# First scores from float32 products, projections in three float32r passes

**Profiler page.** One profiled execution on the slowest core, in us unless ns is written; L12 is line 12 of the kernel. 1 busy time (PEld: TensorE's weight loads), 2 busy tenths in 40 slices (PEclk: granted clock), 3 DMA queues, 4 the chain that ended last, 5 costly groups with the idle time before them and its releaser, 6 DMA issues.

```text
span 739.6 us, 14847 instructions
## 1 busy us (share of the span) xinstructions
PE 704.5 (95%) x5234; PEld 565.4 (76%) x5234; DVE 600.8 (81%) x1432; ACT 491.2 (66%) x828; POOL 241.9 (33%) x235
## 2 busy tenths in 40 slices
PE   7789999999999999998899998999999999999994
PEld 5455665656665666665677788999999999999994
DVE  4888998899789898985789729888888888888752
ACT  3688898878887898893421126666666666666641
POOL 7429607270445500024101211333333333333322
PEclk9999999999999999999999999999999999999997
DMA  7683555242452314000600147777777767777522
GB/s 259 193 227 107 150 157 133 76 132 55 138 147 65 76 41 129 30 1 1 199 30 1 44 167 221 208 204 204 205 204 207 202 200 199 199 200 204 166 43 28
DMA packets 78380, 100.80 MB, mean 136 GB/s; under 512 B 5744, under 2 KB 55280, under 8 KB 78320
## 3 DMA queue, kind: packets, MB, share of 16 engines
q1 hardware_dynamic: 72176, 91.65, 41.6%
q0 software_dynamic: 6144, 8.39, 6.5%
HBM read 82.20 MB, written 17.83 MB: 135 GB/s over the span
## 4 chain that ended last, share of the span: by engine, by line
PE 73%; DVE 12%; ACT 6%; issue 5%; POOL 1%; DMA 1%; SPq 1%; DVEq 0%; POOLq 0%; ACTq 0%
PE ps_t L1352 8%; PE ps_t L1442 7%; PE ps_t L1444 7%; PE ps_t L1443 7%; PE ps_u L1363 6%; PE ps_s L1335 5%; PE ps_s L1557 4%; PE ps_s L1556 4%; PE ps_s L1558 4%; ACT sp L823 3%; PE ps_m L1352 3%; PE ps_u L1444 2%; PE ps_u L1442 2%; PE ps_u L1443 2%; DVE sp L997 2%
## 5 line engine op out<-in xcount | busy, mean ns | idle before, releaser
L823 ACT ACTIVATE sp<-sp,mn 128x512 f32<-128x512 f32 x256 | 181.5, 723 | 40.1 <-DVE mn L997 39.3
L997 DVE CUSTOM_DVE_ANT_0 sp<-ps_s,am 128x512 f32<-128x512 f32 x256 | 172.0, 685 | 26.8 <-PE ps_s L1335 26.0
L1352 PEld LDWEIGHTS ps_t<-ident,sp 128*128 128x128 f32 x776 | 91.9, 141 | 54.6 <-issue 20.7
L1352 PE MATMUL ps_t<-ident,sp 128*128 128x128 f32 x776 | 117.8, 276 | 2.9 <-DVE pt L1005 1.1
L1442 PE MATMUL ps_t<-x_hi,w_hi 128*128 128x256 f32 x384 | 111.4, 290 | 0.8 <-DVE x L1105 0.5
L1444 PE MATMUL ps_t<-x_hi,w_lo 128*128 128x256 f32 x384 | 108.9, 284 | 0.0
L1443 PE MATMUL ps_t<-x_lo,w_hi 128*128 128x256 f32 x384 | 108.9, 284 | 0.0
L794 POOL DMA_INDIRECT xg<-xn_rows,idx x32 | 40.4, 1262 | 208.0 <-DVE wt L1265 203.1
L1335 PE MATMUL ps_s<-ks,qs 96*128 96x512 bf16 x256 | 97.4, 382 | 3.7 <-DMA ks<-k_parts 1.9
L963 ACT ACTIVATE gl<-ps_t 128x256 f32<-128x256 f32 x96 | 36.9, 384 | 78.1 <-PE ps_t L1444 77.1
L368 DVE TENSOR_TENSOR w_lo<-raw,w_hi 128x1024 fp32r<-128x1024 f32 x64 | 77.9, 1218 | 0.0
(11 more groups left out here) (260 smaller groups left out, 1545.9 us busy)
## 6 DMA issues: line engine op xcount, KB each, us to landing
raw<-in_WgT SPq DMA_DIRECT2D x32, 512.0 KB, 3.8
raw<-in_WuT SPq DMA_DIRECT2D x32, 512.0 KB, 3.8
wd<-in_WdT SPq DMA_DIRECT2D x32, 512.0 KB, 4.3
q_stacks<-parts SPq DMA_DIRECT2D x48, 128.0 KB
qs<-q_stacks SPq DMA_DIRECT2D x15, 384.0 KB, 4.5
mk<-in_mask SPq DMA_DIRECT2D x14, 256.0 KB, 5.8
k_parts<-parts SPq DMA_DIRECT2D x24, 128.0 KB
am<-in_adj SPq DMA_DIRECT2D x3, 1024.0 KB, 7.5
```

The costliest lines, as they stand in the source:

```text
L823: act.activation(sp[u % SP_RING][:, :], sp[u % SP_RING][:, :], ACT.Exp, bias=mn[:, u % SP_RING:u % SP_RING + 1], scale=-1.0).then_inc(s_ex ...
L997: dve.tensor_tensor_reduce(sp[u % SP_RING][:, :], ps_s[u % 3][:, :], am[b % 2][:, qt, :], 1.0, LARGEST, ALU.add, ALU.min, mn[:, u % SP_RIN ...
L1352: i = pe.transpose(turn_bank[s][:, P * qt:P * qt + P], sp[(4 * h + qt) % SP_RING][:, P * kt:P * kt + P], ident[:, :])
```

**Starting point.**

| what | before |
|---|---|
| time, median (lowest, highest) | 742.64 us (741.16, 743.73) |
| the profiled execution: time, span | 741.64 us, 739.6 us |
| TensorE products busy | 704.5 us (95%) |
| VectorE busy | 600.8 us (81%) |
| ScalarE busy | 491.2 us (66%) |
| GpSimd busy | 241.9 us (33%) |
| chain that ended last: TensorE, VectorE, ScalarE, issue | 73%, 12%, 6%, 5% |

**Task.**

```python
Q = heads(layernorm(x), Wq, bq)      # (4, 16, 512, 16)
K = heads(ctx, Wk, bk)
V = heads(ctx, Wv, bv)
scores = einsum('bhqd,bhkd->bhqk', Q, K) / sqrt(16) + adj
scores = where(mask == 0, -inf, scores)
x = x + einsum('bhqk,bhkd->bhqd', softmax(scores), V) merged @ Wo.T + bo
x = x + experts(layernorm(x))        # not touched
```

**Modification.** The first group's four heads are now heads 0, 2, 4 and 6, whose rows in q and k begin at rows 0, 32, 64 and 96; their scores are float32 products over 16 rows, taken straight from q and k in pairs on two row groups, without selectors and without the way through DRAM. Later groups take every second head as well. At steps 3 to 10 TensorE makes five identity products each. The inputs and weights of q, k and v are split into a float32r high part and the rest, and each projection product becomes three float32r passes (high by high, high by low, low by high). The parts are made by ScalarE (high), VectorE (low parts of Wk, Wq and the turned x) and GpSimd (parts of ctx, low part of Wv). The first batch's masks are all built by VectorE, GpSimd splits all four of its q and k, the ring of stacks has 2 places for 3, and the moved pieces have 4 sets for 5.

```diff
-K_PART = [0, 1, 2, 0, 1, 0]
 PAIR_RUNS = [(0, 3), (3, 5), (5, 6)]
 STORES = (len(Q_PART), 3)
 
 BATCH_STEPS = 64
-QK_RING = 3
+QK_RING = 2
 SP_RING = 13
-PT_SETS = 5
+PT_SETS = 4
 LAG = 7
 PV_AT, PV_EVERY = 5, 4
 BY_VECTOR = (1, 3, 6, 8, 12, 14)
 
 
-WARM = {"start": 15}
-
-
-BY_TENSOR = 2
-
-
-START = [(-15, "xT", 0, "act", 4), (-15, "xT", 1, "act", 5), (-13, "k", 0, "act", 3), (-11, "q", 0, "act", 6),
-         (-10, "sk", 0, "act", 3), (-9, "sk", 1, "act", 4), (-8, "q", 1, "dve", 0), (-7, "sq", 0, "act", 5),
-         (-6, "sq", 1, "act", 6)]
-START_LATER = [(4, "k", 1, "dve"), (6, "v", 0, "dve"), (8, "v", 1, "dve"), (11, "v", 2, "dve"), (14, "v", 3, "dve")]
+WARM = {"start": 15, "first group": 5}
+
+
+START = [(-15, "xT", 0, "dve", 4), (-15, "xT", 1, "dve", 5), (-13, "k", 0, "act", 3), (-11, "q", 0, "act", 6)]
+START_LATER = [(1, "q", 1, "dve"), (3, "k", 1, "dve"), (5, "v", 0, "dve"), (7, "v", 1, "dve"), (9, "v", 2, "dve"), (11, "v", 3, "dve")]
...
-        wq, wk, wv = [sb(f"w_{n}", [P, DC, D], F32, att) for n in "qkv"]
+        in_high = [sb(f"w_{n}_hi", [P, DC, D], F32R, att) for n in "qkv"]
+        in_low = [sb(f"w_{n}_lo", [P, DC, D], F32R, att) for n in "qkv"]
         ctx_sb = sb("ctx_sb", [P, DC, S], F32, att)
-        xlnT = sb("xlnT", [P, DC, S], F32, att)
+        ctx_hi, ctx_lo = [sb(f"ctx_{n}", [P, DC, S], F32R, att) for n in ("hi", "lo")]
+        xlnT_hi, xlnT_lo = [sb(f"xlnT_{n}", [P, DC, S], F32R, att) for n in ("hi", "lo")]
...
+        first_qk = [t[0][:, 0:2, :].rearrange("p a s -> p (a s)").bitcast(F32) for t in (qs, ks)]
...
+        in_raw = [pt[12 + i][:, :].rearrange("p (c f) -> p c f", c=DC) for i in range(3)]
...
+        def head(g, j):
+
+            return 8 * (g // 2) + g % 2 + 2 * j
+
+        def unit(h, qt):
+
+            return 8 * (h // 2) + 2 * qt + h % 2 if h < 4 else 4 * h + qt
+
+        def head_of(u):
+
+            return 2 * (u // 8) + u % 2 if u < 16 else u // 4
+
+        def tile_of(u):
+
+            return u % 8 // 2 if u < 16 else u % 4
...
                 if s == -1:
                     store_parts(0, 1)
                     store_parts(0, 0)
-                    for G in range(2):
-                        load_qk(G)
+                    load_qk(1)
                     load_adj(1)
                     for k in range(2, 4):
...
-            for t in (sp[SP_RING - 4], sp[SP_RING - 3]):
-                i = pool.memset(t[:, :], 0.0)
-            link(i)
-            pool.wait_ge(s_ident, 1)
-            picked = ident[:, 0:BY_TENSOR * DH].rearrange("p (h d) -> p h d", d=DH)
-            for kind, (lo, hi) in enumerate(PAIR_RUNS):
-                pool.tensor_copy(selectors[0][:, kind, :, lo:hi, :], picked.unsqueeze(2).to_broadcast([P, BY_TENSOR, hi - lo, DH]))
-            for c, kind in enumerate(K_PART):
-                last = pool.tensor_copy(selectors[1][:, kind, :, c, :], picked)
-            last.then_inc(s_sel, 1)
...
-                if n in (2, 3):
-                    wait_job(pool, ("sq", "sk")[n % 2], 0, BY_TENSOR - 1)
                 q, p = q32[n % 2], parts[n % 2]
-                link(pool.tensor_copy(p[:, 0, :], q[:, :]))
-                link(pool.tensor_tensor(q[:, :], q[:, :], p[:, 0, :], ALU.subtract))
+                whole = first_qk[n] if n < 2 else q
...
+            def ctx_low(b, c):
+
+                if b:
+                    pool.wait_ge(s_cin, 16 * (b + 1))
+                    wait_job(pool, "v", b - 1, 3)
+                    link(pool.tensor_copy(ctx_hi[:, c, :], ctx_sb[:, c, :]))
+                else:
+                    pool.wait_ge(s_chi, c + 1)
+                pool.tensor_tensor(ctx_lo[:, c, :], ctx_sb[:, c, :], ctx_hi[:, c, :].bitcast(F32), ALU.subtract).then_inc(s_clo, 1)
+
+            def value_weight_low():
+
+                pool.wait_ge(s_whigh, 3)
+                pool.tensor_tensor(in_low[2][:, :, :], in_raw[2], in_high[2][:, :, :].bitcast(F32), ALU.subtract).then_inc(s_wlow[2], 1)
...
+                if s == -12:
+                    for c in range(DC):
+                        ctx_low(0, c)
                 if s == -1:
-                    for qt in range(2):
-                        build_am(0, qt)
-                    for k in range(2, 4):
+                    for k in (1, 0, 2, 3):
                         split(0, k)
+                if s == 0:
+                    value_weight_low()
...
+                        ctx_low(b, (18, 19).index(r) if b == 1 else (4, 6).index(r))
...
-                    act.activation(parts[n][:, 0, :], m[:, :], ACT.Identity, bias=bias, scale=scale).then_inc(s_high0, 1)
-                    i = act.activation(q32[n][:, :], m[:, :], ACT.Identity, bias=bias, scale=scale)
+                    for at in range(0, S, S if n else S // 2):
+                        i = act.activation(first_qk[n][:, at:at + (S if n else S // 2)], m[:, at:at + (S if n else S // 2)],
+                                           ACT.Identity, bias=bias, scale=scale)
+                        if n == 0 and at == 0:
+                            i.then_inc(s_q0, 1)
                 i.then_inc(s_done["act"], 1)
+
+            def xT_high(j):
+
+                act.wait_ge(s_m, j.n + 1)
+                if j.b:
+                    wait_job(act, "k", j.b - 1, 1)
+                act.activation(xlnT_hi[:, j.i, :], bank(j)[:, :], ACT.Copy).then_inc(s_xhi, 1)
+
+            def input_weight_high(i, signal, count):
+
+                act.wait_ge(signal, count)
+                act.activation(in_high[i][:, :, :], in_raw[i], ACT.Copy).then_inc(s_whigh, 1)
...
+                if s == -15:
+                    input_weight_high(1, s_wk, 16)
+                    act.wait_ge(s_cin, 16)
+                    for c in range(DC):
+                        act.activation(ctx_hi[:, c, :], ctx_sb[:, c, :], ACT.Copy).then_inc(s_chi, 1)
+                    input_weight_high(0, s_w, 16)
+                if s == 0:
+                    input_weight_high(2, s_wv, 16 * 2)
+                for j in jobs:
+                    if j.step == s - 1 and j.kind == "xT":
+                        xT_high(j)
...
+            def input_weight_low(i, count):
+
+                dve.wait_ge(s_whigh, count)
+                dve.tensor_tensor(in_low[i][:, :, :], in_raw[i], in_high[i][:, :, :].bitcast(F32), ALU.subtract).then_inc(s_wlow[i], 1)
...
+                    last = dve.tensor_tensor(xlnT_lo[:, i, :], m[:, :], xlnT_hi[:, i, :].bitcast(F32), ALU.subtract)
...
-                if s == -11:
-                    first_low_parts("k")
-                if s == -9:
-                    first_low_parts("q")
-                    first_am(2)
+                if s in (-11, -10, -9):
+                    first_am(s + 11)
                 if s == 0:
                     dve.wait_ge(s_setup, 4)
-                if s == 3:
+                if s == 2:
...
+                    input_weight_low(1, 1)
+                if s == -14:
+                    input_weight_low(0, 2)
...
-                if G == 0 and h < BY_TENSOR and qt == 0:
-                    wait_job(pe, "sk", 0, h)
-                    wait_job(pe, "sq", 0, h)
-                if u == 4 * BY_TENSOR or (G and u % 16 == 0):
-                    pe.wait_ge(s_qkin[G % QK_RING], 16 * 4 * (G // QK_RING + 1))
-                if u >= 3:
-                    pe.wait_ge(s_added, u - 2)
-                pe.matmul(ps_s[u % 3][:, :], qs[G % QK_RING][:, h, P * qt:P * qt + P], ks[G % QK_RING][:, h, :],
+                if G == 0:
+                    h, qt = head_of(u), tile_of(u)
+                    if u == 0:
+                        wait_job(pe, "k", 0, 0)
+                        pe.wait_ge(s_q0, 1)
+                    if u == QT:
+                        wait_job(pe, "q", 0, 0)
+                    if u % 2 == 0 and u:
+                        pe.wait_ge(s_added, u - 1)
+                    pe.matmul(ps_s[u % 3][:, :], first_qk[0][32 * h:32 * h + DH, P * qt:P * qt + P], first_qk[1][32 * h:32 * h + DH, :],
+                              start=True, stop=True).then_inc(s_score, 1)
+                    return
+                if u % 16 == 0:
+                    pe.wait_ge(s_qkin[G % QK_RING], 16 * 4 * (G // QK_RING + (G % QK_RING > 0)))
+                pe.wait_ge(s_added, u - 2)
+                pe.matmul(ps_s[u % 3][:, :], qs[G % QK_RING][0:96, h, P * qt:P * qt + P], ks[G % QK_RING][0:96, h, :],
                           start=True, stop=True).then_inc(s_score, 1)
 
             scored = [0]
 
             def scores_until(u):
 
+                if 0 <= u < 14:
+                    u = u // 2 * 2 + (3 if u >= 6 else 1)
...
-                    pe.wait_ge(s_exp, 4 * h + 4)
+                    pe.wait_ge(s_exp, unit(h, QT - 1) + 1)
                 wait_emptied(pe, turn_before[s])
                 for qt in range(QT):
-                    i = pe.transpose(turn_bank[s][:, P * qt:P * qt + P], sp[(4 * h + qt) % SP_RING][:, P * kt:P * kt + P], ident[:, :])
```

(129 more changed lines are left out.)

**Outcome.** The kernel now needs 2.9% more time.

| | before | after |
|---|---|---|
| time, median (lowest, highest) | 741.9 us (739.8, 743.7), 4 runs | 763.38 us (763.02, 764.5), 4 runs |
| ratio to before, 95% interval | | 1.0293 (1.0262 to 1.0324) |
| profiled execution: time, span | 741.64 us, 739.6 us | 763.02 us, 761.3 us |

The change makes the kernel 21.5 us slower (763.38 - 741.9). The forecast was slower, 747.5 us; the range ended at 756.

What follows compares the result with a forecast made beforehand. TensorE was taken as the limit from about 45 us to the end of attention, with the start deciding the rest. 11 us lost at the start and 6 given back made +5: 747.5 us, range 739 to 756.

Steps and rivals of the forecast that it cites:

- The main cause: At the start, value_weight_low stands behind all four splits on GpSimd and TensorE waits at step 5; 11 us counted lost.
- The time of the first v product: First group: 11.6 + 7.4 + 6.85 + 7.4 + 1.2 for the subtraction, at about 34.5 us.
- the wait's length: At step 5, TensorE gets to the first v product at about 22 us and stands until about 34.5.
- The first masked score: At the start, without selector products and with masks built on VectorE, it comes some 5 us earlier.
- The way out of the wait: Steps 5 to 14: identity products, three v products and scores, some 15 us; step 14 near 49 us, before 37.7.
- The 6 us that the three passes were to give back: Projections during attention: eight products of each width per batch give 2.0 us, for three batches 6 us.
- The price of a product: Projections: three float32r passes of 512 columns about 0.69 us against 0.86; three of 256 0.36 against 0.43.
- TensorE limits the kernel all through attention: From about 45 us to the end of attention: TensorE busy 39.9 of 40 us, VectorE 34.4.
- The other side: After the stall the queue drains faster or stores land sooner; stall costs 2 us, time 739; chance of faster 0.19.
- the 25 behind the wait: Identity products in steps 5 to 14, on TensorE after the first v product's wait: an estimated 5.4 us.

**Why the prediction was right in direction and wrong in size.**

**The main cause was named and is shown.** The forecast was that the subtraction for the low part of Wv stands behind all four splits of q and k in GpSimd's queue, and that TensorE waits for it at the first product that makes v. The trace after shows it: TensorE idle for 12.92 us, released by that subtraction. With the subtraction put after the second split, and nothing else changed, the kernel took 749.4 us instead of 763.4: 14.0 of the 21.5 us lost are this one place in a queue. The first group of four heads ended 23.7 us late with the wait and 9.0 us late without it.

**The time of the first v product, forecast 34.5 us, was 37.8.** The part from the stores of q on was sized right: 6.58 us from the first store's issue to GpSimd's release (forecast 6.85), 7.44 us for two splits (7.4), 1.23 us for the subtraction (1.2). What came before was too short. The first split began at 13.68 us and not at 11.6, since k's product waited until 11.91 us for GpSimd's low parts of ctx (3.18 us for the two), which the sum did not have. And the first two splits took 8.7 us and not 7.4: while VectorE was busy, GpSimd took up to 0.95 us for a cast and 1.49 us for a subtraction, and 0.61 and 1.15 us while VectorE stood. TensorE came to the wait at 24.9 us, forecast 22, so that the wait's length was right (12.9 us, forecast 12.5) only because both its ends were some 3 us late. The first masked score, forecast 5 us earlier, was 4.2 us earlier in this profile (16.34 us, before 20.52), and about 1 us earlier in the five profiles of changed kernels whose start ran at a lower clock.

**The way out of the wait, forecast 15 us for steps 5 to 14, took 22** (from the first v product at 37.8 us to the turn of step 14's scores at 59.7, forecast 49). This step failed most, by 7 us, and the runs divide them in two. TensorE's own work was sized too small: with the wait taken away and the clock at 1.00 the same stretch took 18.4 us (27.96 to 46.33), and the chain of waits lies on TensorE for all but 0.7 us of it; there a pair of float32 scores held TensorE for 1.06 us, where the sum had 0.43 for each. The other 3.6 us are the half clock, which the sum left out. Behind the wait TensorE resumed at 0.50; with TensorE kept busy on identity products through the wait the clock held at 1.00, and the stretch took 18.4 us again (40.64 to 59.00). That kernel's time was 762.6 us, only 0.8 less, as its first v product came 2.9 us later in its profile. What the half clock costs the whole kernel is therefore not shown more closely than by these two numbers. VectorE, which had stood for 17.2 us, does not hold the way out: it was busy for 10.0 of the 22 us, and from the turn of step 14 to the end of the first group the kernel took 26.6 us with the wait and 25.4 without.

**The 6 us that the three passes were to give back were 2.2.** With the wait taken away they were 2.2 as well (the lag fell from 9.0 to 6.8 us), so they are not the wait made up. The price of a product was right: 0.70 us for three passes over 512 columns, 0.86 us in float32. Wrong was that TensorE limits the kernel all through attention. Its busy share, 39.9 of 40 us, said so, but a matmul's busy time is modelled to the end of a pipelined operation. In the chain of waits of the kernel before, which the forecast had followed in attention only up to 75 us, 16 of the 24 products of 512 columns and 16 of the 24 of 256 columns lie on the chain. Shorter by 0.16 and 0.07 us, these could give 3.7 us. Around the last two v products of batch 1 the chain passes through VectorE and ScalarE:

```profile
92.29 0.69 DVE sp L997
...
95.03 0.41 DVE xn L1040
95.44 0.33 DVE va L1060
95.77 0.53 DVE sp L997
...
101.18 0.61 ACT sp L823
101.79 0.49 ACT pt L830
```

A shorter product saves nothing in such a stretch. Why of the 3.7 us only 2.2 came is not shown; the change puts the low parts of the turned x on VectorE as well. The three misses, 3.3 us up to the first v product, 7 on the way out and 3.8 in the passes, make 14 of the 16 us between forecast and result.

**The other side, 739 us if the wait cost little, was not there.** The forecast gave it as the strongest way to a gain. Even with the wait taken away the kernel took 749.4 us, 7.2 us more than before. The first 16 score tiles then lasted 30.4 us from the first mask to the seventeenth (19.47 to 49.87 us), before the change 20.1 us (20.52 to 40.59). A pair of float32 scores held TensorE 1.06 us where two scores took 0.44 us before. With bfloat16 products over the same rows the time was 746.2 us, and without identity products as well 744.9 us. So float32 scores are worth about 3 us, with overlapping intervals. What stays, 3.1 us, fits a second wait of 3.6 us behind GpSimd's splits, for the layer normalization's factors; that is read from the trace and not tested. Nor did a run take back the masks that VectorE now builds, or the order of the scores in pairs, so their shares are open.

**The 40 identity products cost nothing net.** The forecast booked 5.4 us for the 25 behind the wait. Taking all out changed the time by 0.9 us with the wait and 1.0 us without it. They hold the clock: without the wait and without them it was 0.50 from 30 to 42 us, and a pair of scores took 2.01 us instead of 1.06.

**What to carry to other kernels.**

When work is moved onto another engine, write down that engine's queue in program order, with what each entry waits for: a 1.2 us subtraction behind two entries that wait for a transfer cost 14 us, and moving it up by two entries gave them back. A wait at the start is not always made up later: of 14.7 us that it cost at the end of the first group, 14.0 were left at the end of the kernel. And the clock can add to it: TensorE resumed at 0.50, and the stretch behind the wait took 22.0 us instead of 18.4. Read a saving from the chain of waits of each stretch where it falls, over the whole length, and not from a busy share.

**What the hardware showed beyond that.**

The granted clock does not go by TensorE's busy time in the records: with the subtraction moved up and no identity products, TensorE made float32 scores over 16 rows, turns and v passes and was busy 12.00 of 12 us from 30 to 42 us, and the clock was 0.50 (1.2 GHz); in the kernel that differs only by five identity products at each of steps 3 to 10 it was 1.00 (2.4 GHz). After the idle time of 12.9 us it stood at 0.50 as well. The Trainium skill (TensorE: Matmul & The Clock Gate, "HAM oscillation — how this bites in real kernels") describes the like for waits on a DMA, behind which TensorE resumes at the lower clock; the trace agrees, for a wait on GpSimd.

Two float32 products over 16 rows, in two row groups, took 1.06 us together, and one over 128 rows 0.86 us. In bfloat16 the pair was recorded with 0.40 us, and a single score over 96 rows with 0.38 us. The Trainium skill (TensorE: Matmul & The Clock Gate, "Part 3: Packing small matmuls — row/col tiling") says that products on distinct row groups run at the same time. The trace agrees: the pair took far less than twice 0.86 us in float32, and hardly more than one product in bfloat16.

The start differs from run to run. In five of the seven profiles of the changed kernels the mean clock granted over the first 20 us was 0.83 (0.50 from 12 to 16 us), and a pass of 512 columns then took 0.43 us; in the others it was 1.00 and 0.23 us. In two of the five the wait for the low part of Wv stands, and there the first v product came at 40.6 us, against 37.8 us in the change's profile at 1.00.
